# State-space stage: the product of input and B row moves from GpSimd to VectorE

## The edit

The product u * B runs on VectorE, ahead of the step's two scans, and reads B from its PSUM bank. The ScalarE copies and the `b_wide` buffers go. B is broadcast one step ahead instead of three, once the step's products have read the bank. GpSimd keeps only the two powers of each chunk.

```diff
# TensorE
             def broadcast_b(c, p, n):
-                k = c * N_STATE + n
                 if n == 0:
                     pe.wait_ge(s["split"], c + 1)
-                after(pe, s["b_wide"], k)
+                after(pe, s["drive"], (c * N_STATE + n) * NH)
                 pe.matmul(bank_b[:], pick[0:112, n, :], proj[p][0:112, :], start=True, stop=True).then_inc(s["b_bank"], 1)
...
-                    broadcast_b(c + (n + AHEAD) // N_STATE, (g + (n + AHEAD) // N_STATE) % 2, (n + AHEAD) % N_STATE)
+                    broadcast_b(c + (n + 1) // N_STATE, (g + (n + 1) // N_STATE) % 2, (n + 1) % N_STATE)
# ScalarE
-            def copy_wide(c, n):
-                k = c * N_STATE + n
-                act.wait_ge(s["b_bank"], k + 1)
-                after(act, s["drive"], (k + 1 - WIDE) * NH)
-                act.activation(b_wide[n % WIDE][:], bank_b[:], ACT.Copy).then_inc(s["b_wide"], 1)
...
-                    copy_wide(c + (n + AHEAD) // N_STATE, (n + AHEAD) % N_STATE)
# VectorE, in chunk()
                 for n in range(N_STATE):
                     for h in range(NH):
+                        if n == 0:
+                            dve.wait_ge(s["u"], (c + 1) * NH)
+                        dve.wait_ge(s["b_bank"], c * N_STATE + n + 1)
+                        dve.tensor_tensor(drive[n % 2][h][:], u[g][:, h, :], bank_b[:], ALU.mult).then_inc(s["drive"], 1)
+                    for h in range(NH):
                         k = (c * N_STATE + n) * NH + h
# GpSimd, in chunk()
-                    if n == 0:
-                        pool.wait_ge(s["u"], (c + 1) * NH)
-                    for h in range(NH):
-                        k = (c * N_STATE + n) * NH + h
-                        pool.wait_ge(s["b_wide"], c * N_STATE + n + 1)
-                        after(pool, s["state"], k - 2 * NH + 1)
-                        pool.tensor_tensor(drive[n % 2][h][:], u[g][:, h, :], b_wide[n % WIDE][:], ALU.mult).then_inc(s["drive"], 1)
```

More of the change, by code:

```diff
@@ L505, in mamba_phase @@
     G, NH = 2, 2
-    AHEAD = 3
-    WIDE = 4
     SUB = CH // P
@@ L538, in mamba_phase @@
         dt = ph.sb("dt", [P, NH, CH])
-        b_wide = [ph.sb(f"b_wide{r}", [P, CH]) for r in range(WIDE)]
         drive = [[ph.sb(f"drive{r}{h}", [P, CH]) for h in range(NH)] for r in range(2)]
@@ L561, in mamba_phase @@
             "proj", "proj_hi", "dt_raw", "split", "v", "v_abs", "v_relu", "v_exp", "v_log", "dt", "cum", "decay", "u",
-            "b_bank", "c_bank", "b_wide", "drive", "state", "carried", "part", "summed", "y1", "y2", "mean", "centred",
+            "b_bank", "c_bank", "drive", "state", "carried", "part", "summed", "y1", "y2", "mean", "centred",
             "squared", "var", "var_copied", "power", "diag", "spread", "spread_copied", "out", "weighted", "added")}
@@ L676, in _ @@
             pe.wait_ge(s["out_bias"], 1)
-            for n in range(AHEAD):
-                broadcast_b(0, 0, n)
+            broadcast_b(0, 0, 0)
             broadcast_c(0, 0, 0)
@@ L768, in _ @@
                 norm(1, n)
-            for n in range(AHEAD):
-                copy_wide(0, n)
             chunk(0, 0, True)
```

## The program it belongs to

```python
proj = xc @ W_xproj                        # dt_raw, B (16 rows), C (16 rows)
dt = softplus(dt_raw @ W_dt + b_dt)
decay = exp(A * cumsum(dt, within chunks of 64))
def step(state, inp):                      # per token
    x_t, dt_t, dec_t, B_t, C_t = inp
    state = state * dec_t[..., None] + (dt_t * x_t)[..., None] * B_t[:, None, None, :]
    y_t = einsum('bhdn,bn->bhd', state, C_t)
    return (state, y_t)
...
y = y + xh * D_skip
y = y.reshape(b, L, D_INNER) * silu(z)
# layer norm of y, then y @ W_out
```

## Where the time went without the edit

| | |
|---|---|
| median of 3 runs | 3880.24 us |
| the profiled execution, its own time | 3878.22 us |
| its span | 3876.2 us |
| mean granted TensorE clock | 0.896 of full speed |
| state-space stage, end of its last VectorE operation | about 791 us into the span |
| VectorE / GpSimd / ScalarE / TensorE busy, 480 to 600 us | 112.47 / 70.11 / 37.79 / 86.79 of 120 us |
| the same, 240 to 360 us | 108.14 / 71.33 / 36.90 / 94.15 of 120 us |

### Its profile

The page is one execution under the profiler, slowest core; times in us unless marked ns, Lnnn a source line. Parts: engine busy times, 40 slices in busy tenths (PEclk is TensorE's granted clock), DMA queues, the critical chain, the costliest instruction groups (busy, mean ns, idle before and its releaser), DMA issues. The chain is left out here.

```text
span 3876.2 us, 51512 instructions
## 1 busy us (share of the span) xinstructions
PE 3273.5 (84%) x13984; PEld 1817.6 (47%) x13984; DVE 2327.3 (60%) x3506; ACT 2088.1 (54%) x3466; POOL 1107.5 (29%) x1102
## 2 busy tenths in 40 slices
PE   5778777769999885799999849999974999996897
PEld 2333333347777533455555427777732222222444
DVE  5998999945555544576667465555566122234676
ACT  3332333257777621255555527777732899992434
POOL 3665665513333311011111103333322000001313
PEclk8897988879999867699999959999976999997897
DMA  2000000000000022312212130000011111112000
GB/s 82 1 1 0 1 0 0 0 2 1 0 0 0 14 67 83 88 42 48 56 41 48 20 94 1 0 0 0 0 46 64 41 41 42 44 36 55 7 0 27
DMA packets 44979, 106.20 MB, mean 27 GB/s; under 512 B 8997, under 2 KB 11606, under 8 KB 43974
## 3 DMA queue, kind: packets, MB, share of 16 engines
q1 hardware_dynamic: 44870, 105.00, 9.8%
HBM read 67.43 MB, written 33.82 MB: 26 GB/s over the span
## 5 line engine op out<-in xcount | busy, mean ns | idle before, releaser
L1399 DVE TENSOR_REDUCE attnbs_halves<-attnbs_bank_a 128x1 f32<-128x512 f32 (+3 forms) x768 | 388.6, 552 | 176.8 <-PE attnbs_bank_a L1291 142.5
L1851 ACT ACTIVATE attnas_PT<-attnas_ST 128x1024 f32<-128x1024 f32 x512 | 471.3, 1136 | 40.2 <-PE attnas_ST L1798 40.2
L905 POOL TENSOR_TENSOR mamba_drive<-mamba_u,mamba_b_wide 128x512 f32<-128x512 f32 x256 | 405.8, 1606 | 277.4 <-ACT mamba_b_wide L740 115.8
L1385 ACT ACTIVATE attnbs_PT<-attnbs_bank_b 128x512 f32<-128x512 f32 (+3 forms) x768 | 339.0, 496 | 240.2 <-PE attnbs_bank_b L1301 237.1
L663 PE MATMUL mamba_bank_y<-mamba_part,const_ident 128*128 128x512 f32 x512 | 324.4, 720 | 149.5 <-DVE mamba_part L868 149.3
L740 ACT ACTIVATE mamba_b_wide<-mamba_bank_b 128x512 f32<-128x512 f32 x131 | 78.0, 596 | 462.3 <-PE mamba_bank_b L623 456.5
L1289 PE MATMUL attnbs_bank_a<-attnbs_KA,attnbs_QA 120*128 120x512 f32 (+3 forms) x768 | 276.2, 383 | 55.4 <-DMA attnbs_KA<-attnb_k 54.7
L1301 PE MATMUL attnbs_bank_b<-attnbs_QA,attnbs_KA 122*128 122x512 f32 (+3 forms) x768 | 292.0, 401 | 23.8 <-ACT attnbs_PT L1385 19.2
L1809 PE MATMUL attnas_O<-attnas_PT,attnas_VA 128*32 128x512 f32 x2048 | 274.3, 608 | 8.8 <-DVE attnas_sums L1865 7.8
L1464 POOL TENSOR_SCALAR_AFFINE_SELECT attnbs_PT<-attnbs_PT 128x256 f32<-128x256 f32 x256 | 104.5, 408 | 556.6 <-ACT attnbs_PT L1385 552.5
L1798 PE MATMUL attnas_ST<-attnas_QA,attnas_KA 32*128 32x512 f32 x1024 | 213.9, 499 | 45.9 <-DMA attnas_KA<-attna_k 44.2
(11 more groups left out here) (423 smaller groups left out, 7104.4 us busy)
## 6 DMA issues: line engine op xcount, KB each, us to landing
attnbs_QA<-attnb_rel SPq DMA_DIRECT2D x16, 768.0 KB
attnas_QA<-attna_q SPq DMA_DIRECT2D x128, 64.0 KB
attnb_rel<-attnbr_rows SPq DMA_DIRECT2D x16, 384.0 KB, 3.0
attnbs_QA<-attnb_q SPq DMA_DIRECT2D x96, 64.0 KB
attnbs_KA<-attnb_k SPq DMA_DIRECT2D x96, 64.0 KB
moe_a_experts_raw<-in_ffn_w SPq DMA_DIRECT2D x2, 2304.0 KB, 11.6
attnb_experts_raw<-in_ffn_w SPq DMA_DIRECT2D x2, 2304.0 KB, 14.8
attnb_o<-attnbs_res SPq DMA_DIRECT2D x17, 256.0 KB
```

Of the source, the lines that this page charges most:

```text
L905: pool.tensor_tensor(drive[n % 2][h][:], u[g][:, h, :], b_wide[n % WIDE][:], ALU.mult).then_inc(s["drive"], 1)
L1385: act.activation(PT[q % RING][:, g, 0:width], bank_b[u % RING][:, 0:width], ACT.Exp).then_inc(s["exp"], 1)
L1399: dve.tensor_reduce(halves[:, g, nt, half:half + 1], bank_a[at % RING][:, 0:width], AX.X, ALU.max).then_inc(s["maxed"], 2)
L1851: act.activation(PT[u % RING][:, 2 * pr:2 * pr + 2, :], ST[bank_of[u, pr]][:], ACT.Exp).then_inc(s["exp"], 1)
```

## Expected

VectorE's own time was taken to set the state-space stage's pace: +160 us of products, 107 us given back, 15 us of waits off, about +38 us, 3918 us; 3886 to 3942 in 8 of 10, slower by over 0.2% at 0.82.

## On the chip

New time over old: 1.0135, so slower.

The changed kernel takes 3927.61 us (median of 4 runs, 3922.54 to 3936.8) against 3878.07 us (4 runs, 3873.58 to 3883.28): ratio 1.0135, 95% interval 1.0113 to 1.0158, so 49.5 us slower by the medians. The profiled execution has a span of 3925.0 us, 48.8 us more than before.

The account below looks back on a forecast made before the run.

Parts of the forecast that it names:

- its two terms: State-space stage: VectorE's busy time, +53 us, and its waits, 15 us taken off.
- What the product costs on VectorE: 256 products of an SBUF tile with a PSUM bank, priced like the C products: about +160 us on VectorE.
- What VectorE gets back: Without GpSimd's products, scans give back 94 us, diag and X operations 13 us, together 107 us.
- The forecast of 2.44 us a pair: VectorE's scan pairs take 2.44 us while GpSimd rests, against 3.18 us each over the stage; 128 x 0.74 = 94 us back.
- The 3.44 us pair: Scan pair on VectorE with a GpSimd pair running inside it, set against 2.44 us while GpSimd rests.
- VectorE's busy time in all: Sum on VectorE in the state-space stage: +160 - 107 = +53 us.
- VectorE's waits: Waits in the state-space stage, 41.0 us of them before the C products, change in all by 15 us off.
- both sides: C-product waits (41.0 us) shrink as steps lengthen; new waits for B come from one bank, one step ahead.
- The forecast's place for them: VectorE will wait for B after TensorE's convolution burst; no separate size given.
- The sum: +53 us on VectorE less 15 us of waits: about +38 us, 3918 us.

## Review

### Why the prediction was right

The forecast was 3918 us, slower, and the time is 3927.61 us. The main cause stands: the product was moved onto VectorE, the engine that already set the pace of the state-space stage. It costs 256 passes there and gives back only what GpSimd's products had taken from VectorE's scans and a few other operations. VectorE's busy time in the stage rose by 37.7 us, and its waits by 7.5 us, because B is now needed at the start of each step from a single bank filled one step ahead. That the sum came so near is partly luck: its two terms missed by 15 and 22 us in opposite directions. Point by point:

- **What the product costs on VectorE**, forecast 160 us: a pair takes 1.20 us from its start to the next operation's, times 128 is 153.6 us. Right, 6 us too high, because a pair's duration (1.25 to 1.27 us) counts an overlap with its neighbour.
- **What VectorE gets back**, forecast 94 us from the scans and 13 us from the diag and X operations: the scans fell by 100.6 us (406.4 to 305.8), the other two by 7 x (1746 - 683) + 7 x (1595 - 742) ns = 13.4 us. The forecast of 2.44 us a pair was right in size (measured 2.39), but the row it came from was misread: GpSimd was not at rest during that pair, its products began inside it, at 511.78 us. The 3.44 us pair was the one that found GpSimd's pair already under way, with 1.19 us left to run. That GpSimd's products were the reason is shown from two sides. With them cut to 8 of 512 columns in the kernel before and all else in place, the scans took 306.1 us and the program 3789.7. With 256 idle GpSimd products put back beside the changed kernel so that they were under way when the scans began, the scans took 468.1 us and the program 156.8 us more.
- **VectorE's busy time in all**, forecast +53 us: measured +37.7 (676.8 to 714.6 us). The product cost 6 us less and the scans gave back 7 us more than forecast.
- **VectorE's waits**, forecast 15 us shorter: this is the step that failed. They grew by 7.5 us (94.8 to 102.2). The forecast had named both sides, less waiting for the C bank and new waiting for B, but took the first as the larger. With the product moved and B's route left as it was (copied by ScalarE, three steps ahead) the waits did shrink by 14.8 us and the kernel took 3905.8 us. The single bank, one step ahead, put 22 us of waits back: 50.9 us for B, in place of 40.9 us for C. The forecast's place for them was right: TensorE's convolution of the next chunk (7.03 us in one piece). Right behind it stand 44.9 of the 50.9 us; before, 37.2 of the 40.9 us stood in the two steps behind it. With the copies kept it was 27.0 us, because VectorE could still do the step's products and scans before it had to wait for C; now it stops at the start of the step.
- **The sum**: +37.7 and +7.5 make the stage's 45.2 us, where +38 was forecast: busy time 15 us below the forecast, waits 22 us above it.
- **How the 49.5 us divide**: about 26 us (3905.8 less 3879.6, the kernel before beside it) for moving the product, and about 22 us (3927.6 less 3905.8) for the new route of B. The two were measured in different sessions and add to 48. That the distance matters is shown: with the copies kept and the distance cut from three to one, the time rose by 96 us, and the waits behind the convolution came to 51.9 us. The rest of that run's waits stand behind ScalarE's copies, many of them at a lower TensorE clock, so the 96 us do not size the distance in the changed kernel. Cutting the convolution in two in the changed kernel brought the waits behind it from 44.9 to 27.0 us, but other waits for B grew from 6.0 to 25.4 us, each behind a stretch in which TensorE's granted clock was 0.50 to 0.78; the time stayed at 3923.8 us. What the single bank costs apart from the distance was not tested.

The Trainium skill, page "SBUF — State Buffer", section "Who interferes with whom", says that VectorE and GpSimd share a port pair under an exclusive lock, that a VectorE instruction with two SBUF inputs contends with a GpSimd instruction that reads SBUF, and that one with at most one SBUF input (outside the two-port modes) does not. The traces agree on which operations are slowed: scans, with two SBUF inputs, took 1265 and 1204 ns with GpSimd out of the way and 1868 and 1865 ns with its products started just ahead of them, while the products with a PSUM operand kept their 667 and 677 ns with GpSimd's products under them. The port itself does not show in a trace.

### What to carry to other kernels

Work taken from an idle engine and given to the one that sets the pace is worth moving only if that engine gets back more than it takes on: here 114 us came back for 153.6. Before freeing VectorE of GpSimd's interference by doing the work itself, look whether GpSimd's operations can be timed under VectorE operations that read PSUM, where they did not lengthen the scans. No run tried this with the real products; what is known is that shrinking them to 8 columns, without moving any work, took 90 us off the kernel before, and that idle products so timed still cost the changed kernel 28 us. And a prefetch distance is a buffer against the longest lump of the engine that fills it. Here, shortening it from three to one while removing a copy moved the wait behind the same 7.03 us lump to the start of a step, where it came to 5.82 us in a chunk, against 3.50 us with the product moved and the copies kept; the moved wait has to be priced.

### What the runs showed of the hardware

What GpSimd's SBUF work cost the scans depended on its moment. Two runs added 256 GpSimd products of one size, on one constant tile, to the changed kernel, and nothing waited for them. They left the 256 scans at 305.7 us when most of their time fell under PSUM-reading operations, and raised them to 468.1 us when they started just ahead of the scans. A scan already under way was not lengthened (2.33 us a pair with GpSimd's pair arriving inside it). Where GpSimd came first, the two engines' operations came out longer in turn: product 1.04 us, scan 1.76, product 1.96, scan 1.99. In the kernel before, GpSimd's own pair took 2.50 us when it began while VectorE waited (at 345.15 us) and 3.39 us when it began under a scan (at 511.78 us). The Trainium skill, page "SBUF — State Buffer", section "Who interferes with whom", says that the order of issue decides who blocks. The two runs agree, with the scans at 305.7 and 468.1 us. So GpSimd's busy share alone does not tell what it costs VectorE: 361 us of idle products (in the run that left the scans alone) and 378 us (in the run that stretched them) were 129 us apart in the program's time.
